# Gate's chain one chunk in front, one row loaded in place of a chunk, and casts moved to ScalarE

### What is the reference?

```python
x = act_qdq(x)                                   # 16 bits, one scale for the whole tensor
up = act_qdq(x @ lpbq_dequant(w_up).T)           # x: 16 x 512 rows of 512, 1536 outputs
gate = act_qdq(x @ lpbq_dequant(w_gate).T)
sig = fixed_qdq_u16(jax.nn.sigmoid(gate))
gate = act_qdq(gate * sig)
o = act_qdq(gate * up)
return o @ lpbq_dequant(w_down).T                # a residual is added by the caller
```

### What does the change do?

In the up stage ACT does the gate's quantization and sigmoid of chunk n+1 ahead of the copy of up chunk n, DVE forms gate product n+1 ahead of the maxima of chunk n, and SP follows that order (`pass_gate`). For chunk 0 ACT copies up first. The last chunk is taken in three pieces of 1024, 512 and 512 elements.

After the last maximum, DVE also reduces `rmax` per partition to one column; PE transposes this column into a row of PSUM, and DVE finds the partition that holds the largest bound. SP then loads one row of 2048 elements of up and of gate product, spread as 128 elements on 16 partitions, in place of a chunk. The branch's test has one more operation (`near_row`). PE's idle matmuls are 13 ahead of the transpose and 40 behind it.

In the down stage chunk 0 is prepared in four quarters and PE takes it quarter by quarter. For chunks 1 to 5 the cast is a Copy on ACT (`cast_o`), and the residual of chunk n stands on DVE behind the scaled product of chunk n+1. The four loads of x tiles stand three chunks later in SP's queue.

```diff
+            def up_pair(i, chunks=6):          # ACT
+                for m in range(chunks):
+                    at_start = isinstance(i, int) and i == 0 and m == 0
+                    if at_start:
+                        evac(0, 0, 0, u_mm, u_red, u_stored, u_evac)
+                    sigmoid_of(6 * i + m + 1, m + 1, 3 * i + (m + 1) // 2)
+                    if not at_start:
+                        evac(6 * i + m, m, 3 * i + m // 2, u_mm, u_red, u_stored, u_evac)
+                    magnitude(6 * i + m, m, 3 * i + m // 2)
...
+            for q, (products, count) in enumerate(((u_part_mm, 2 * NCH - 1), (u_part_mm, 2 * NCH), (u_mm, NCH))):
...
+            def up_pair(i, chunks=6):          # DVE
+                for m in range(chunks):
+                    gate_product(6 * i + m + 1, m + 1, 3 * i + (m + 1) // 2)
+                    up_maxima(6 * i + m, m, 3 * i + m // 2)
...
+            V.tensor_reduce(row_max[:, :], rmax[:, 0:NCH], AX.X, ALU.max).then_inc(u_rmax, 1)
             dve.wait_ge(uma_ok, 1)
             link(V.max(top[:, :], rall[:, 0:NCH]))
-            V.max_index(top_at[:, :], top[:, :], rall[:, 0:NCH]).then_inc(top_ok, 1)
-            dve.wait_ge(top_ok, 1)
+            link(V.max_index(top_at[:, :], top[:, :], rall[:, 0:NCH]))
+            dve.wait_ge(tr_done, 4 * B + 1)
+            link(V.max(row_top[:, :], row_ps))
+            link(V.max_index(row_at[:, :], row_top[:, :], row_ps))
+            V.scalar_tensor_tensor(at_sb[:, :], top_at[0:1, 0:1], float(P), row_at[0:1, 0:1],
+                                   ALU.mult, ALU.add).then_inc(top_ok, 1)
...
-            for q in range(2):
-                for dst, scr in ((p_top, up_scr), (g_top, g_scr)):
-                    sp.dma_start(dst[:, halves[q]], scr[bass.ds(at, 1), :, halves[q]].rearrange("a p n -> p (a n)")).then_inc(top_in[q], 16)
+            for dst, scr in ((p_row, up_scr), (g_row, g_scr)):
+                rows = scr.rearrange("n p (q c) -> (n p) q c", q=16)
+                sp.dma_start(dst, rows[bass.ds(at, 1)].rearrange("a q c -> (a q) c")).then_inc(top_in, 16)
             load_gate_product(1)
             load_up(1)
...
-            with pe.Fori(0, 24):
-                for _ in range(4):
-                    keep_busy(0, wu_hi[:, 0, 0:P], wu_hi[:, 0, 0:S])
+            for _ in range(13):
+                keep_busy(0, wu_hi[:, 0, 0:P], wu_hi[:, 0, 0:S])
+            pe.wait_ge(u_rmax, NCH + 1)
+            T.transpose(row_ps, row_max[:, :], ident[:, :]).then_inc(tr_done, 1)
+            for _ in range(40):
+                keep_busy(0, wu_hi[:, 0, 0:P], wu_hi[:, 0, 0:S])
...
             for n in range(2, 9):              # ACT
                 quant_up(n)
+                if n < 7:
+                    cast_o(n - 1)
...
-            plain_o(0, halves)                 # DVE
+            plain_o(0, quarters)
+            quant_o(1)
             for n in range(1, 6):
-                plain_o(n, [slice(0, CH)])
-            quant_o(6)
+                quant_o(n + 1)
+                plain_lower(n)
...
-                if n == 3:                     # SP
+                if n == 6:
                     load_x(0, "c11")
                     load_x(0, "c21")
-                if n == 5:
+                if n == 8:
                     load_x(0, "c22")
                     load_x(0, "c12")
```

More of the change, by code:

```diff
@@ L218, in adaln_ffn @@
         halves = [slice(q * CH // 2, (q + 1) * CH // 2) for q in range(2)]
+        quarters = [slice(q * CH // 4, (q + 1) * CH // 4) for q in range(4)]
+        pieces = [halves[0], quarters[2], quarters[3]]
         pz, py, ptr = 0, [1, 2, 3], 4
@@ L679, in _ @@
                 unit_sums(d)
+            pool.wait_ge(u_rmax, NCH)
             all_max(um_ok, 1, rmax[:, :], rall[:, :], uma_ok)
@@ L892, in up_chunk, with sigmoid_of @@
                 nc.scalar.activation(up_abs, raw[m % 2], ACT.Abs).then_inc(up_abs_ok, 1)
[L894 to L897, removed]
+            def sigmoid_of(n, m, uses):
+                gate_sigmoid(n, m % 2, uses, gin_in, gq_ok, su_ok, gg_ok, sig_ok)
+            def up_pair(i, chunks=6):
[7 more added lines that the diff above has]
+                    magnitude(6 * i + m, m, 3 * i + m // 2)
+                    if m % CPB == 2 and chunks == 6:
                         upper_h(2 * i + m // CPB + 2, m // CPB)
+            sigmoid_of(0, 0, 0)
             up_pair(0)
@@ L902, in _ @@
                 up_pair(i)
[L903 to L907, removed]
+            up_pair(B // 2 - 1, 5)
             act.wait_ge(u_stored[1], 16 * (NCH // 2 - 1))
-            act.wait_ge(u_red[0], NCH // 2)
-            for q, (products, count) in enumerate(((u_half_mm, NCH), (u_mm, NCH))):
+            for q, (products, count) in enumerate(((u_part_mm, 2 * NCH - 1), (u_part_mm, 2 * NCH), (u_mm, NCH))):
+                v = pieces[q]
                 act.wait_ge(products, count)
-                nc.scalar.activation(raw[1][:, halves[q]], half1[1][:, halves[q]], ACT.Copy).then_inc(u_evac[1], 1)
+                nc.scalar.activation(raw[1][:, v], half1[1][:, v], ACT.Copy).then_inc(u_evac[1], 1)
                 act.wait_ge(u_evac[1], NCH // 2 + q)
-                nc.scalar.activation(up_abs[:, halves[q]], raw[1][:, halves[q]], ACT.Abs).then_inc(up_abs_ok, 1)
+                if q == 0:
+                    act.wait_ge(u_red[0], NCH // 2)
+                nc.scalar.activation(up_abs[:, v], raw[1][:, v], ACT.Abs).then_inc(up_abs_ok, 1)
             def quant_top(n):
@@ L929, in _ @@
             quant_up(0)
-            for q in range(2):
-                act.wait_ge(top_in[q], 32)
-                nc.scalar.activation(u_top[:, halves[q]], p_top[:, halves[q]], ACT.Abs, scale=k("cu")).then_inc(d_uq, 1)
+            act.wait_ge(top_in, 32)
+            nc.scalar.activation(u_row, p_row, ACT.Abs, scale=K[0:16, names.index("cu"):names.index("cu") + 1]).then_inc(d_uq, 1)
             quant_up(1)
@@ L1401, in up_chunk @@
                 V.tensor_scalar(rmax[:, bass.ds(n, 1)], gu_max[:, 0:1], 1.0, None, ALU.mult).then_inc(u_rmax, 1)
[L1403 to L1408, removed]
+            def up_pair(i, chunks=6):
+                for m in range(chunks):
+                    gate_product(6 * i + m + 1, m + 1, 3 * i + (m + 1) // 2)
+                    up_maxima(6 * i + m, m, 3 * i + m // 2)
+                    if m % CPB == 2 and chunks == 6:
+                        lower_h(2 * i + m // CPB + 2, m // CPB)
+            V.memset(omax[:, NCH:NCH + 2], 0.0).then_inc(d_red, 1)
+            gate_product(0, 0, 0)
             up_pair(0)
@@ L1412, in _ @@
                 up_pair(i)
[L1413 to L1419, removed]
+            up_pair(B // 2 - 1, 5)
             dve.wait_ge(u_rmax, NCH - 1)
-            for q in range(2):
+            for q, v in enumerate(pieces):
@@ L1706, in _, with ffn @@
             transposes(B - 1)
-            def ffn(w_hi, w_lo, split, evac, done, earlier, half_done):
+            def ffn(w_hi, w_lo, split, evac, done, earlier, part_done):
                 def pair_of_batches(i):
```

110 lines of the change are left out of this document (61 added, 49 removed).

### Where does the old version spend its time?

The page is one execution under the profiler, slowest core; times in us unless marked ns, Lnnn a source line. Parts: engine busy times, 40 slices in busy tenths (PEclk is TensorE's granted clock), DMA queues, the critical chain, the costliest instruction groups (busy, mean ns, idle before and its releaser), DMA issues.

```text
span 1649.4 us, 19646 instructions
## 1 busy us (share of the span) xinstructions
PE 1605.7 (97%) x7248; PEld 733.0 (44%) x7248; DVE 1368.7 (83%) x1486; ACT 977.1 (59%) x770; POOL 215.3 (13%) x153
## 2 busy tenths in 40 slices
PE   8888979999999999999999999999999999999999
PEld 3444434444444444444444444444444444444444
DVE  4986788898889988798888888888779989899972
ACT  3565566333333332687787787787567776777630
POOL 1043000000010100111211211100000211222121
PEclk9999999999999999999999999999999999999999
DMA  9662502552556676787777777777797666766611
GB/s 360 225 228 93 195 1 102 215 188 107 183 174 211 188 248 209 274 271 265 263 261 258 265 258 259 257 253 252 296 370 265 250 249 239 272 229 256 237 70 51
DMA packets 107582, 364.90 MB, mean 221 GB/s; under 512 B 11954, under 2 KB 18658, under 8 KB 88050
## 3 DMA queue, kind: packets, MB, share of 16 engines
q1 hardware_dynamic: 98786, 347.15, 59.8%
q10 hardware_dynamic: 8720, 16.78, 2.8%
HBM read 217.72 MB, written 146.17 MB: 221 GB/s over the span
## 4 chain that ended last, share of the span: by engine, by line
PE 79%; DVE 10%; ACT 5%; issue 3%; DMA 2%; POOL 1%; SPq 0%; DVEq 0%; ACTq 0%; POOLq 0%
PE psum L1727 10%; PE psum L1726 10%; PE psum L1725 10%; PE psum L1769 9%; PE psum L1771 9%; PE psum L1770 9%; PE psum L1838 6%; PE psum L1839 6%; PE psum L1840 6%; PE psum L1631 2%; PE psum L1646 2%; DVE wgs L1489 2%; DMA hmem<-up_scr 1%; ACT hmem L960 1%; POOL hmem L687 1%
## 5 line engine op out<-in xcount | busy, mean ns | idle before, releaser
L1725 PE MATMUL psum<-hmem 128*128 128x512 f16 x768 | 291.1, 379 | 0.0
L1726 PE MATMUL psum<-hmem 128*128 128x512 f16 x768 | 291.1, 379 | 0.0
L1727 PE MATMUL psum<-hmem 128*128 128x512 f16 x768 | 291.1, 379 | 0.0
L1769 PE MATMUL psum<-hmem,wgs 128*128 128x512 f16 x672 | 254.7, 379 | 3.9 <-DVE hmem L1261 3.0
L1770 PE MATMUL psum<-hmem,wgs 128*128 128x512 f16 x672 | 254.7, 379 | 0.0
L1771 PE MATMUL psum<-hmem,wgs 128*128 128x512 f16 x672 | 254.7, 379 | 0.0
L1838 PE MATMUL psum<-hmem 128*128 128x512 f16 x532 | 202.3, 380 | 6.1 <-ACT hmem L975 4.4
L1839 PE MATMUL psum<-hmem 128*128 128x512 f16 x532 | 202.3, 380 | 0.0
L1840 PE MATMUL psum<-hmem 128*128 128x512 f16 x532 | 202.2, 380 | 0.0
L1206 DVE CUSTOM_DVE_ANT_0 hmem<-psum,hmem 128x512 f32<-128x512 f32 x192 | 127.6, 688 | 39.7 <-PE psum L1771 37.3
L1395 DVE TENSOR_REDUCE umax<-hmem 128x2048 f32 (+1 forms) x47 | 107.5, 2286 | 52.1 <-ACT wgs L892 48.2
(11 more groups left out here) (202 smaller groups left out, 2653.8 us busy)
## 6 DMA issues: line engine op xcount, KB each, us to landing
gate_scr<-hmem SPq DMA_DIRECT2D x48, 1024.0 KB, 5.0
hmem<-gate_scr SPq DMA_DIRECT2D x48, 1024.0 KB, 7.1
hmem<-up_scr SPq DMA_DIRECT2D x48, 1024.0 KB, 6.4
up_scr<-hmem SPq DMA_DIRECT2D x47, 1024.0 KB, 4.6
hmem<-xT_in SPq DMA_DIRECT2D x16, 1024.0 KB, 5.5
hmem<-x_in SPq DMA_DIRECT2D x16, 1024.0 KB, 6.6
wgs<-g_scr SPq DMA_DIRECT2D x32, 512.0 KB, 7.2
hmem<-xT_in SPq DMA_DIRECT2D x32, 512.0 KB, 4.6
```

The lines of the kernel that those rows point to most:

```text
L1725: T.matmul(half[m % 2][:, o, :], hi, ah, start=(kt == 0), stop=False)
L1726: T.matmul(half[m % 2][:, o, :], hi, al, start=False, stop=False)
L1727: last = T.matmul(half[m % 2][:, o, :], lo, ah, start=False, stop=(kt == HK - 1))
L1769: T.matmul(bank[:, g, :], hi, mh, start=first, stop=False, skip_group_check=chained)
```

### How long did it take before?

| | |
|---|---|
| median of 3 runs | 1654.28 us (1651.05 to 1655.6) |
| the profiled execution | 1651.27 us, its span 1649.4 us |
| PE busy | 1605.7 us, 97% of the span |
| DVE, ACT, POOL busy | 83%, 59%, 13% |
| granted TensorE clock, mean | 0.991 |

### What happened to the run time?

New time over old: 0.9948, so faster.

The changed kernel took 1645.26 us (median of 5 runs, 1643.94 to 1645.46), the kernel before in the same set 1654.28 (5 runs, 1651.05 to 1656.02): a ratio of 0.9948 [0.9934, 0.9961], 9.0 us less. Two more sets gave 0.9951 [0.9936, 0.9966] and 0.9961 [0.9948, 0.9973], with medians 8.8 and 6.8 us apart; the mean of the three differences is 8.2. The forecast was 9.5 us less, 1644.8. The profiled execution took 1645.46 us, its span is 1643.7.

What follows compares the result with a forecast made beforehand. PE was taken as the bound, at work 97% of the span, so only shorter PE work or closed gaps count. Terms -3.7 + 1.0 - 7.2 - 1.5 + 1.4 + 0.5 = -9.5 gave 1644.8 us, range 1640.5 to 1650.

Steps and rivals of the forecast that it cites:

- 10.1 us earlier: Start of `quant_up(8)`, ahead of the first pair's gaps: 12.5 MB at 2.7 us per MB brings it 10.1 us sooner.
- End of the up stage: Last gate product done a chunk earlier and last chunk taken in pieces: the lookup starts 3.7 us earlier.
- lookup: Finding the row after the up stage: a maximum, an index and one small operation add 1.0 us, bounds 0.6 and 2.0.
- Row load: Load of one row between the stages, on an idle queue: lands 2.3 us after its issue.
- rival (e): Between the stages, the row load gains nothing, hidden by stores or `quant_up(0)`, leaving -6 us; 0.18 together with the slow-head rival.
- The flag's branch: Ahead of the first down product: the reduction shrinks but the branch does not, taking 1.15 us, before 1.27.
- Start of the up stage: At the first chunks, ACT's new order makes PE wait once, 0.4 to 0.5 us; taken as +0.5.
- Clock: First 4 us of the down stage: the 1.5 us lost at low clock goes away; bound 0.
- Given back: Gaps behind the first pair: PE comes 11.5 us earlier, their releasers 10.1, so 1.4 us turns into waiting.
- (a): Between the stages, a slow head: row lands after 5.2 us or DMA stream slower, 1647.7 us; 0.18 with the no-row-gain rival.
- (b): First pair's preparation: casts waiting for DVE hold up ScalarE's quantizations and loads, -4.5 us in all, 1649.8; chance 0.09.
- (d): Behind the first pair: the chain moves more than PE and later gaps (6.3 us) shrink, up to -13.5, 1640.8; chance 0.08.

Runs made afterwards that it cites:

- r_after: The changed kernel as it is, run again in a second set: 1643.85 us, ratio 0.9951 to the kernel before.
- r_after2: The changed kernel as it is, run again in a third set: 1645.51 us, ratio 0.9961 to the kernel before.
- e_x_early: Changed kernel with the loads of the first x tiles back at chunks 3 and 5, as before the change: 1648.22 us, ratio 0.9972 to the kernel before.
- e_half_gate: Changed kernel loading only the left half of the gate products of chunks 1 to 8, engine work unchanged: 1643.33 us, ratio 0.9940 to the kernel before.
- e_x_late: Changed kernel with the loads of the first x tiles moved later, to chunks 8 and 10: 1643.65 us, ratio 0.9952 to the kernel before.
- e_no_store_wait: Changed kernel reading a fixed row, without waiting for the last stores ahead of its load: 1645.60 us, ratio 0.9963 to the kernel before.
- e_fill25: Changed kernel with the last run of idle matmuls cut from 40 to 25: 1643.74 us, ratio 0.9953 to the kernel before.
- e_cast_dve: Changed kernel with the casts of chunks 1 to 5 back on VectorE: 1643.89 us, ratio 0.9943 to the kernel before.
- e_gate_back: Changed kernel with the up stage alone in its old order, gate n beside copy n: 1646.34 us, ratio 0.9963 to the kernel before.
- e_chunk: Changed kernel loading, quantizing and multiplying the whole chunk in halves instead of one row: 1651.66 us, ratio 0.9995 to the kernel before.
- e_carry: Changed kernel with the second carry copy of pair 1 moved ahead of a quantization: 1645.37 us, ratio 0.9961 to the kernel before.

### Why the prediction held, and which term did not

**The mechanism was right, the size of one term was not.** The gain is that of the chain of ACT and DVE behind `quant_up(8)`, and PE's larger gain at the start of the down stage is given back in the gaps. The time was 9.0, 8.8 and 6.8 us less where 9.5 was forecast, mean 8.2; the gap, 7.9, 8.6 and 8.5 us sooner, mean 8.3. So what the mechanism is worth is some 8.3 us, and that the first set came within 0.5 of the forecast is in part luck.

**The term that was mis-sized** is "10.1 us earlier" for `quant_up(8)`, worked out as 12.5 MB at 2.7 us per MB. It came 7.9, 8.5 and 8.5 us earlier. It has two parts. `quant_up(1)` starts 510.89 us behind the start of the up stage, only 6.9 us sooner than before (1186.57 - 668.83 = 517.74): its load is issued at 1174.77 and waited for until 1180.35, 5.6 us. From there to `quant_up(8)` it takes 31.5 us in the first profile, 30.3 in r_after, 30.4 in r_after2, and 32.5 before, so 1.0 to 2.3 more. A price by the byte, drawn from a stretch with the DMA engines full, holds in one direction only: 1 MB more in e_x_early cost 2.0 us with the engines at 1.01, but e_half_gate and e_x_late took 1.75 and 1 MB out ahead of load 8 and gained nothing. By the timelines the loop of issue, landing and quantization over two buffers then holds the pace, at nearly the same length. That is argued from timelines and not shown by an experiment: a third buffer was not tried, nor is it settled why 1 MB needs 7 us with less beside it.

**End of the up stage** (-3.7) **and lookup** (+1.0): the last row maximum was to be there 2.3 us behind PE's last result. That is at 1167.2 (the matmuls for nobody begin at 1167.02, and 0.2 stands between the two as before); L1453 ends at 1169.64, 2.4 behind it. The row's number was there 502.2 us behind the start of the up stage, 0.1 from the forecast (1171.0 - 668.83). The maximum and the index cost 0.29 and 0.28 us, and the lookup as a whole 0.9 more than before.

**Row load** (2.3): it landed in 1.5. The Trainium skill (DMA: Bandwidth & Descriptors, "Anatomy of one DMA") puts the fixed part of a DMA issued from GpSimd at about 2.0 us; the prediction carried that figure over to a load that SP issues, and this row is below it. But rival (e) was half true: SP waited 4.3 us for the last store, and that cost 0.8 to 1.0 (e_no_store_wait). The two errors cancel, and the first down matmul came at 510.81 where 510.97 was forecast.

**The flag's branch** (1.15): 1176.77 - 1175.89 = 0.88, with 0.60 of it idle. **Start of the up stage** (0.5): up to 0.4; the up stage as a whole is 0.3 longer in the first profile (the matmuls for nobody begin 497.56 us behind its start, 497.27 before). The 1.2 us for the rounding of a gate chunk is right (1.23 in the kernel before), but not "by the reduction's element rate", which would give twice that. **Clock** (-1.5): the first chunk did run at 1.00, and e_fill25 shows that this is worth nothing at the end, since the chain decides. **Given back** (+1.4): 3.8 us in the first profile and 2.8 in the two others, counted as there from the end of the first pair; this is the mis-sized `quant_up(8)` again, seen from PE.

**Rivals.** (a): the stream was slower than forecast, by 2 us, not by 5; the Trainium skill (same page, "Where 436 GB/s comes from") has 358 GB/s as the bound, and the changed kernel's 34.5 us at a mean of 387 disagree. (b): ScalarE did wait for DVE, 1.68 us ahead of the first cast, so that the quantizations of chunks 3 and 4 stood behind casts and not behind loads, one of the prediction's own signs of being wrong; e_cast_dve shows that this cost nothing. (c): no wait of PE in the steady part. (d): the later gaps did not shrink, 6.3 us before and 8.4 after.

**Behind the gap**, the profiles differ for no reason of the code: from its end to the end of the span r_after takes 356.8 us, r_after2 356.8 and the first profile 359.6. The window of r_after over the same stretch behind the gap shows it, 25 matmuls where the first profile's (above) has 12 recorded:

```profile
1284.00:1289.00 5.00, 5.00 (x25) 2.24 (x23) 3.46 (x3) 4.97 (x4) 4.49 (x1) 1.00 0.87 311
```

The clock stayed at 1.00 in one execution and fell to 0.50 in the other. The other profiles bear it out. In the 5 us behind the same gap e_no_store_wait and e_fill25 have 0.50 and 359.4 us left to the end of the span, and e_x_early, e_x_late, e_cast_dve, e_gate_back, e_half_gate and e_chunk 0.66 to 0.73 and 357.8 to 358.5. The kernel before had 0.66 and 358.0, so the first pair of profiles (5.8 us apart) shows 1.5 us less than the gap's 7.9 for this alone. One pair of profiles is a worse witness than the medians.

### What carries over to other kernels?

Find the one operation through which every later gap moves, and price each edit by what it does to that, not to the engine that is busiest: here a quantization some 45 us behind the end of the up stage had a fixed 72.2 us between it and the last large gap. Where DMA engines look full, take bytes out before you price by the byte: more bytes cost here and fewer gave nothing, as the loop of issue, landing and use over two buffers has almost the same length. A gap that is reordered away (e_carry) shows up at the next join unless work has left the engines.

### What was not expected of the hardware?

- A load of 8 or 4 KB landed 1.5 to 1.7 us after its issue with nothing ahead of it, where 16 of 4.5 KB early in the kernel, among large loads, had a median of 5.2.
- A 1 MB load needed 7.1 us with the engines 0.99 busy and 7.3 with 2 MB less loaded and the engines 0.91 busy.
- After the same gap of 3.65 us, the same kernel ran on at a granted clock of 1.00 twice and of 0.50 once, worth 2.8 us; seven other kernels with this gap had 0.66 to 0.73 once each.
- Executions of kernels that are the same up to there reached the up stage between 667.84 and 672.87 us.
